# Turning the softmax maxima of all heads at once, and setting the ones rows head by head

**Profile.** One profiled execution on the slowest core, in us unless ns is written; L12 is line 12 of the kernel. 1 busy time (PEld: TensorE's weight loads), 2 busy tenths in 40 slices (PEclk: granted clock), 3 DMA queues, 4 the chain that ended last, 5 costly groups with the idle time before them and its releaser, 6 DMA issues.

```text
span 568.3 us, 7517 instructions; the slowest of 8 cores (561.7 to 568.3 us)
## 1 busy us (share of the span) xinstructions
PE 437.6 (77%) x2552; PEld 287.2 (51%) x2552; DVE 405.6 (71%) x916; ACT 283.2 (50%) x564; POOL 147.6 (26%) x81
## 2 busy tenths in 40 slices
PE   0677789687978797899998564667666869999884
PEld 0234466454654565679884222223222356788763
DVE  6888834625673655136657679999999886898994
ACT  1123254453635344653546565454444234888974
POOL 7600300102130001001101038666567110122234
PEclk9989999987997999999999755988797785999998
DMA  5051800020001400000001537959786000000001
GB/s 124 3 166 26 257 5 1 2 44 13 1 2 26 105 1 1 2 1 2 1 0 12 142 53 177 155 116 160 158 149 74 0 1 1 1 0 2 2 0 37
DMA packets 17237, 28.72 MB, mean 51 GB/s; under 512 B 1496, under 2 KB 5872, under 8 KB 17072
## 3 DMA queue, kind: packets, MB, share of 16 engines
q1 hardware_dynamic: 17200, 28.25, 23.6%
HBM read 24.31 MB, written 0.66 MB: 44 GB/s over the span
## 4 chain that ended last, share of the span: by engine, by line
PE 38%; DVE 22%; issue 19%; ACT 13%; POOL 2%; DMA 2%; SPq 1%; POOLq 0%; DVEq 0%; ACTq 0%
DVE sb_mx L1017 5%; PE ps_wide L675 3%; DVE ps_wide L1197 3%; PE ps_am L693 3%; PE ps_bb L778 3%; PE ps_am L778 3%; PE ps_wide L603 2%; DVE sb_stack L1207 2%; ACT sb_stack L1598 2%; PE ps_wide L661 2%; DMA sb_k_masked<-sb_tmp 2%; ACT sb_stack L1614 2%; PE ps_wide L842 2%; ACT sb_tmp L1476 2%; ACT sb_stack L1599 2%
## 5 line engine op out<-in xcount | busy, mean ns | idle before, releaser
L821 PE MATMUL ps_wide<-sb_stack,sb_first 128*128 128x512 f32 x128 | 75.2, 730 | 34.8 <-DVE sb_stack L1207 34.8
L1727 POOL TENSOR_TENSOR sb_stack<-sb_stack 128x1024 f32<-128x1024 f32 x32 | 74.5, 2353 | 53.5 <-DVE ps_wide L1197 29.0
L821 PEld LDWEIGHTS ps_wide<-sb_stack,sb_first 128*128 128x128 f32 x128 | 27.4, 229 | 80.2 <-DVE sb_stack L1207 60.2
L1476 ACT ACTIVATE sb_tmp<-ps_wide 128x384 f32<-128x384 f32 x92 | 42.9, 490 | 42.4 <-PE ps_wide L679 27.8
L675 PE MATMUL ps_wide<-sb_masks 128*128 128x256 bf16 x128 | 37.4, 292 | 11.4 <-ACT sb_tmp L1476 6.4
L1017 DVE TENSOR_REDUCE sb_mx<-ps_wide 128x2 f32<-128x512 f32 (+1 forms) x48 | 31.0, 685 | 20.0 <-PE ps_wide L650 20.0
L1570 ACT ACTIVATE ps_bb<-sb_tmp,sb_rest 128x255 f32<-128x255 f32 x64 | 27.2, 463 | 30.8 <-DVE ps_wide L1197 30.8
L1687 POOL TENSOR_TENSOR sb_turned<-sb_turned,sb_stack 128x512 f32<-128x512 f32 x16 | 22.0, 1383 | 77.4 <-ACT sb_stack L1614 77.4
L1716 POOL TENSOR_TENSOR sb_rstd<-sb_ve,sb_minus_half 128x4 f32<-128x4 f32 (+1 forms) x10 | 13.0, 1298 | 110.4 <-DVE sb_ve L1313 86.7
L1197 DVE TENSOR_TENSOR_SCAN ps_wide<-ps_am,sb_stack 128x512 f32<-128x512 f32 x32 | 37.8, 1215 | 2.8 <-POOL sb_stack L1727 2.5
L1570 ACT ACTIVATE ps_am<-sb_tmp,sb_rest 128x255 f32<-128x255 f32 x64 | 27.5, 464 | 23.5 <-DVE ps_wide L1197 23.4
(11 more groups left out here) (231 smaller groups left out, 1180.7 us busy)
## 6 DMA issues: line engine op xcount, KB each, us to landing
sb_stack<-bc_scratch SPq DMA_DIRECT2D x32, 256.0 KB, 7.7
sb_res<-bc_scratch SPq DMA_DIRECT2D x16, 256.0 KB, 7.6
sb_tmp<-bc_scratch SPq DMA_DIRECT2D x16, 256.0 KB, 7.2
sb_k_masked<-sb_tmp SPq DMA_DIRECT2D x16, 192.0 KB
sb_gu_raw<-in_gate_up SPq DMA_DIRECT2D x2, 1024.0 KB, 9.3
sb_w_raw<-in_w SPq DMA_DIRECT2D x1, 1024.0 KB, 8.2
sb_attn<-in_attn SPq DMA_DIRECT2D x1, 704.5 KB, 7.1
sb_rest<-in_rest SPq DMA_DIRECT2D x1, 524.5 KB, 6.1
```

Of the source, the lines that this page charges most:

```text
L821: mm(my.wide.buf(("y", chunks[c][0])), ident[:, :], my.hsr.buf(use), start=False, stop=(use[1:] == (NCH - 1, 1)), skip_group_check=True).t ...
L1476: A(my.pr.buf(use), my.wide.buf(use)[:, 0:PROB], ACT.Exp, scale=SCALE).then_inc(my.wide.sem_free(use), 1)
L1727: G(my.dbr.buf(use).rearrange("p (j d t) -> p j d t", j=2, d=ND), my.brow[:, c % ROW_BUFS, :, :].unsqueeze(2).to_broadcast([P, 2, ND, S]), ...
```

**Starting point.**

| what | us |
|---|---|
| median of 3 runs (lowest, highest) | 569.97 (569.5, 570.74) |
| the profiled execution, its own time | 570.09 |
| its span on the slowest core (core 4) | 568.3 |
| spans of the 8 cores | 561.7 to 568.3 |
| TensorE busy in the span | 437.6 (77%) |
| VectorE busy | 405.6 (71%) |
| ScalarE busy | 283.2 (50%) |
| GpSimd busy | 147.6 (26%) |
| 0 to 245 us (attention), TensorE busy | 186.0 |
| 245 to 568 us (the rest), TensorE and VectorE busy | 251.6 and 264.7 |

**Computes.**

```python
# layer 0: causal attention, 16 heads of 8, with rope and projections wq, wk, wv, wo
score = einsum('bhqd,bhkd->bhqk', q, k) / sqrt(8)      # -inf above the diagonal
attn  = softmax(score, axis=-1);  x = (attn @ v) @ wo.T + bo
# layer 0, second block
x = x + attention(layernorm(x))                        # again 16 heads of 8, causal, no rope
x = x + moe(layernorm(x))                              # 8 experts of 256, top 2, gelu
# layer 1
x = x + mamba(layernorm(x))                            # 256 channels, 16 states, scan over 256 steps
x = moe(x)                                             # 16 experts of 128, top 4, gated
```

**Patch.** The maxima of all 16 heads of a sequence are turned by two matmuls, with 32 columns of weights each, into the 32 rows from 96 to 127 of one bank. ScalarE takes the high words of the 32 rows (256 columns), VectorE makes the rows from them, in place in a scratch tile, and the same 32 rows are then copied into all four q groups, two by ScalarE and two by VectorE. Since each group now holds the maxima of all heads, the ones in `ks` are set for each head by itself: 16 transfers of two rows of 2 KB for a pair, out of a shared tile of ones, in place of 4 transfers of two rows of 8 KB; they are issued in the slot of the last zeroing and no longer in the first spread slot, and `take_values` does not wait for them. The five `MERGE` strings are new in all their length; the beginning of two of them is shown.

```diff
 MERGE = {
     "sync": (
-        "1010000010001100100101100111011001110110001100001000010010110001101000100010010010101110001010010001"
+        "1000001000001011011101110110111010000100100111100000101110001100011100000000010011110011111000101010"
...
     "vector": (
-        "1000000101010011101000010101000110110001010001001011010000001000011101001001111101011001101010101011"
+        "0000110001110011010100010001000010011110001001011001010010110011001011010011001001011110101001000100"
...
@@ -238,7 +238,7 @@
     up = [("k", 0), ("k swapped", 0), ("q", 0), ("q swapped", 0)] if a == 0 else [("k", 1), ("q", 1)]
     up += [("spread", a, which, g) for which in "kq" for g in (0, 1)]
     for s in range(NSEQ):
-        up += max_uses(a, s, (0, 1)) + [("mT", a, s, half) for half in range(2)]
+        up += max_uses(a, s, (0, 1)) + [("mT", a, s)]
     return up + [("st", a, s, h) for s in range(NSEQ) for h in range(H)]
 
 
@@ -314,7 +314,6 @@
         self.yhh, self.yhl = yh[:, 0:T], yh[:, T:2 * T]
         self.words = {("k", 0): self.qs[0], ("k", 1): self.qs[1], ("q", 0): self.yhh, ("q", 1): self.yhl}
         self.top_high = yh
-        self.ones = turned[:, T:2 * T]
 
         res = sb("res", [P, 2 * T])
         self.x1, self.xa = (res[:, i * T:(i + 1) * T].rearrange("p (t c) -> p t c", c=C) for i in range(2))
@@ -385,6 +384,7 @@
         self.high_out, self.low_out = signal("high_out"), signal("low_out")
         self.zeroed, self.ones_in, self.masked = signal("zeroed"), signal("ones_in"), signal("masked")
         self.doubled, self.high_top = signal("doubled"), signal("high_top")
+        self.act_tops, self.dve_tops = signal("act_tops"), signal("dve_tops")
         self.acc0_ready, self.base_ready = signal("acc0_ready"), signal("base_ready")
         self.turn_copied, self.low_ready = signal("turn_copied"), signal("low_ready")
         self.exp_ready = signal("exp_ready")
@@ -433,7 +433,7 @@
         conv_w, wx, decay, wout = (t.rearrange("p (d n) -> p d n", d=ND) for t in (conv_w, wx, decay, wout))
         wdt = sb("wdt", [2 * NS + NDT, DIN])
         w2 = sb("w2", [P, E0 * 2, C])
-        with nc.sbuf_tensor("sb_spreads", [P, 4 * P], F32R) as spreads:
+        with nc.sbuf_tensor("sb_spreads", [P, 4 * P], F32R) as spreads, nc.sbuf_tensor("sb_ones", [P, T], F32) as ones:
             spreads_f = spreads[:, :].bitcast(F32)
             spread_by = {word: spreads[:, i * P:(i + 1) * P] for i, word in enumerate(WORD_AT)}
         down = sb("down", [P, E1, C])
@@ -473,6 +473,7 @@
              (experts1_loaded, LOAD_EXPERTS1), (late_loaded, LOAD_LATE), (down_loaded, LOAD_DOWN)))
         high_ready, low_split = sem("high_ready"), sem("low_split")
         half_set, low_set, spreads_ready = sem("half_set"), sem("low_set"), sem("spreads_ready")
+        ones_set = sem("ones_set")
         spread_steps = Signal(sem("spread_steps"))
         consts_ready = sem("consts_ready")
         decay_ready = sem("decay_ready")
@@ -485,14 +486,14 @@
                 for dst, src in loads:
                     sp.dma_start(dst, src).then_inc(loaded, 16)
 
-            def ones(my):
-
-                sp.wait_ge(*my.zeroed.at(ZEROS))
-                sp.wait_ge(*my.steps.at(1))
-                for j in range(4):
-                    rows = slice(TOP + j, TOP + 8, 4)
-                    sp.dma_start(my.ks_f[rows, :].rearrange("p (g j t) -> p g j t", g=HG, t=T)[:, :, j, :],
-                                 my.ones[rows, :].unsqueeze(1).to_broadcast([2, HG, T])).then_inc(my.ones_in.sem, 16)
+            def head_rows(my, n):
+
+                if n == ZEROS - 1:
+                    sp.wait_ge(*my.zeroed.at(ZEROS))
+                    sp.wait_ge(ones_set, 1)
+                for h in range(H) if n == ZEROS - 1 else ():
+                    rows = slice(TOP + h // 4 * 8 + h % 4, TOP + h // 4 * 8 + 8, 4)
+                    sp.dma_start(my.ks_f[rows, h * T:(h + 1) * T], ones[rows, :]).then_inc(my.ones_in.sem, 16)
 
             def mask_heads(my, a):
 
@@ -505,14 +506,13 @@
 
             def spread(my, a, which):
                 if which == "k":
-                    if a == 0:
-                        ones(my)
                     mask_heads(my, a)
 
             def load_down(my):
 
                 if my is pairs[-1]:
                     for pair in pairs:
+                        sp.wait_ge(*pair.ones_in.at(16 * H))
                         for line, g in ((pair.wide, 1), (pair.am, 2), (pair.bb, 3)):
                             sp.wait_ge(*line.filled(("spread", 1, "q", g)))
                     load(LOAD_DOWN, down_loaded)
@@ -568,7 +568,7 @@
                     load(LOAD_EXPERTS1, experts1_loaded)
                     load(LOAD_LATE, late_loaded)
 
-            work = {"spread": spread, "max": late_loads, "route0": load_down, "dbc": dbc, "times": chunk, "store": store}
+            work = {"zero": head_rows, "spread": spread, "max": late_loads, "route0": load_down, "dbc": dbc, "times": chunk, "store": store}
             for n, slot, *which in slots["sync"]:
                 if slot in work:
                     work[slot](pairs[n], *which)
@@ -637,7 +637,7 @@
                     for q in range(HG):
                         pe.wait_ge(*my.bank_line(q).released(("spread", a, "q", q)))
                     pe.wait_ge(*my.masked.at(16 * 4 * (a + 1)))
-                    pe.wait_ge(*my.ones_in.at(16 * 4))
+                    pe.wait_ge(*my.ones_in.at(16 * H))
                 qt, n = (1, S) if g < 2 else (0, P)
                 heads = T // n
                 for j in range(4):
@@ -652,16 +652,14 @@
 
             def max_turn(my, a, s):
 
+                use = ("mT", a, s)
                 pe.wait_ge(*my.doubled.at(NSEQ * a + s + 1))
-                for half in range(2):
-                    use = ("mT", a, s, half)
-                    pe.wait_ge(*my.wide.emptied(use))
-                    for i in range(2):
-                        for t in range(2):
-                            last = mm(my.wide.buf(use)[TOP:TOP + 8, (2 * i + t) * P:(2 * i + t + 1) * P],
-                                      my.mx[:, 2 * s + t, 2 * half + i, :, :].rearrange("p b j -> p (b j)"), ident,
-                                      start=True, stop=True)
-                    last.then_inc(my.wide.sem_full(use), 1)
+                pe.wait_ge(*my.wide.emptied(use))
+                for t in range(2):
+                    last = mm(my.wide.buf(use)[TOP:P, t * P:(t + 1) * P],
+                              my.mx[:, 2 * s + t, :, :, :].rearrange("p g b j -> p (g b j)"), ident,
+                              start=True, stop=True)
+                last.then_inc(my.wide.sem_full(use), 1)
 
             def scores(my, a, s, h):
 
@@ -669,8 +667,8 @@
                 dst = my.wide.buf(use)
                 pe.wait_ge(*my.wide.emptied(use))
                 if h == 0:
-                    for half in range(2):
-                        pe.wait_ge(*my.wide.released(("mT", a, s, half)))
+                    pe.wait_ge(*my.act_tops.at(2 * (NSEQ * a + s + 1)))
+                    pe.wait_ge(*my.dve_tops.at(2 * (NSEQ * a + s + 1)))
                 s0, g = s * S, h // 4
                 mm(dst.rearrange("p (b q) -> p b q", q=S)[:, :, 0:P], identb, mask_kq.unsqueeze(1).to_broadcast([P, 2, P]),
                    start=True, stop=False, skip_group_check=True)
@@ -994,8 +992,6 @@
 
                 use = ("v", a)
                 dve.wait_ge(*my.am.filled(use))
-                if a == 0:
-                    dve.wait_ge(*my.ones_in.at(16 * 4))
                 for t in range(NT):
                     v = my.am.buf(use)[:, t * P:(t + 1) * P].rearrange("p (h d) -> p h d", d=HD)
                     to = my.vaug[:, t, 0:H * (HD + 1)].rearrange("p (h d) -> p h d", d=HD + 1)[:, :, 0:HD]
@@ -1026,19 +1022,16 @@
 
             def top_rows(my, a, s):
 
-                for g in (0, 2):
-                    dve.wait_ge(*my.bank_line(g).released(("spread", a, "q", g)))
+                use, rows, cols = ("mT", a, s), slice(TOP, P), slice(s * S, (s + 1) * S)
                 dve.wait_ge(low_set, 1)
-                rows, cols = slice(TOP, TOP + 8), slice(s * S, (s + 1) * S)
-                for half in range(2):
-                    use = ("mT", a, s, half)
-                    dve.wait_ge(*my.high_top.at(2 * (NSEQ * a + s) + half + 1))
-                    for i in range(2):
-                        at = slice(i * S, (i + 1) * S)
-                        last = V.scalar_tensor_tensor(
-                            out=my.qs[2 * half + i][rows, cols], in0=my.top_high[rows, half * T + i * S:half * T + (i + 1) * S],
-                            scalar=low_rows[rows, 0:1], in1=my.wide.buf(use)[rows, at], op0=ALU.mult, op1=ALU.add)
-                    last.then_inc(my.wide.sem_free(use), 1)
+                dve.wait_ge(*my.high_top.at(NSEQ * a + s + 1))
+                tops = my.top_high[rows, T + s * S:T + (s + 1) * S]
```

(65 more changed lines are left out.)

**Predicted.** The prediction took the attention's chain of waits through the eight turns of the maxima as bounding the end. It counted 7 us of turn saving, zero for the new order and nothing for the ones transfers: 563 us, range 554 to 572.

**Effect.** Change in run time: -1.0%.

The changed kernel takes 563.13 us (median of 6 executions, 562.55 to 564.27) against 569.74 us for the kernel before (median of 6, 567.01 to 570.88). The ratio is 0.990 with an interval of 0.9873 to 0.9928, so it is 6.6 us or 1.0% faster.

The account below looks back on a forecast made before the run.

Parts of the forecast that it names:

- The turn's length: Attention, turn of the maxima: about 2.4 us with handoffs after 3.5 us, 1.1 us shorter, eight times 9 us.
- The passes: TensorE in one turn of the maxima: 4 matmul passes in place of 16, about 0.6 us.
- the high-word instruction: ScalarE in one turn: one instruction with half the columns, between 0.3 and 0.59 us, say 0.4 us.
- The share that counts: Attention: 7 of the 9 us saved over eight turns were counted as gain.
- the discount: Attention: 7 us counted in place of 9 us, as the other pair fills part of a turn.
- The new order: Order of all slots, whole kernel: the large unknown, put at zero, give or take 6 us.
- The ones transfers: Sync queue, attention: sixteen issues cost 11.4 us, through before each pair's masks; counted as nothing.
- The rival that these transfers hold a whole attention back by 10 us: Pair 1's sixteen transfers delay its masks and attention by 10 us, giving 574 us; chance of any slower kernel 0.15.
- VectorE was to lose 7 us of work: VectorE in the turns of the attention: about 0.85 us less work a turn, 7 us in all.

**Why the prediction was right in its sum, and where its terms were off.**

The forecast was 563 us, and the changed kernel takes 563.13 us, 1.0% less than before. The main cause is that the turn of the maxima needs 4 matmul passes of TensorE in place of 16, and that this time lies on the path that sets the end. With the 12 passes put back in each of the eight turns, and nothing else, the kernel took 573.5 us, 10.4 us more, for 10.5 us of added TensorE work; 8.4 us of the 10.4 were lost by the last score matmul of the attention. That was measured in the new order; in the old one the turn was only changed as a whole.

**The turn's length: right.** It was put at 2.4 us after 3.5 us, and the first turn lasts 2.4 us. The passes were put at 0.6 us and took 0.62, the high-word instruction at 0.4 us and took 0.38. The Trainium skill, "TensorE: Matmul & The Clock Gate", section "Step-by-step: what each phase is for", says that the throughput of matmuls goes by the number of columns that stream through, one each cycle. The trace agrees in this: a pass that streams 128 columns against 8 columns of weights and one against 32 take the same 273 ns, and 16 passes in a row take 1.93 us with either. So packing four groups into one set of weights costs nothing in the passes; the load of the weights took 110 ns in place of 90. The Trainium skill, "ScalarE: Activation LUTs", section "Step-by-step: what each stage is for", gives one element a cycle in each lane, 0.833 ns. The trace agrees here too: between 590 ns for 512 columns of 8 rows and 376 ns for 256 columns of 32 rows lie 0.84 ns for each of the 256 columns, with four times the rows making no difference to be seen.

**The share that counts: right in size for the old order.** 7 of 9 us were counted as a gain, since the other pair fills part of a turn. With the new turn and the old order of all slots the kernel took 561.8 us, 7.9 us less than before (6.8 us in a first go of two executions). The reason given for the discount was not seen: in the attention this kernel was 10.1 us ahead (9.3 us in the first go), all of the 9 us and more.

**The new order: the term was right as a sum and wrong as a picture.** It was put at zero, give or take 6 us. The changed kernel and the same kernel in the old order differ by 1.4 us, within their intervals. But this is a sum of two real terms, and that they cancel is luck. Up to the scans the new order helps: with the new order there and the old one from the scans on the kernel took 557.9 us, 3.9 us less than with the old order throughout (561.8 us; 5.2 us less than in its first go, beside which it was run); its first scan starts 4.1 us earlier. From the scans on it hurts: 563.1 us against 557.9 us, 5.3 us. In that stage the scans last up to 127.3 us on a core with the new order and 121.2 us with the old, while GpSimd waits up to 8.7 us at once for broadcast rows on the slowest core and VectorE for GpSimd; that wait is a part of the cost, and the rest was not taken apart.

**Order and turn are not independent.** The forecast added them. The new order with the old turn took 575.8 us, 1.3% more than before, and with the new turn its attention ends 12.4 us earlier than before (last score matmul at 230.1 us in place of 242.6). The old order with the new turn gets 10.1 us of that, the new order with the old turn 2.1 us. In the whole time the turn is worth 7.9 us in the old order; in the new one, put back together with its two halves of 8 rows, it cost 15.3 us, part of which lay behind the scans.

**The ones transfers: no cost, by another way than forecast.** Sixteen issues were put at 11.4 us and took 9.9 us for one pair and 10.2 us for the other. They were to be through before the masks of pair 1. They were not: the masks were ready to go at 43.2 us and were issued at 49.06 us. It cost next to nothing on the path: on the slowest core no matmul of the changed kernel waited for the masks, and 1.8 us at most on another, where the kernel before had 6.8 us of such waits on its slowest core. The new order did this and not the transfers, as with the new order alone these waits are 1.9 us at most too. With the old turn and the new order, setting the ones head by head measured 578.5 us against 575.8 us without; the intervals overlap, so a small cost isn't excluded. The rival that these transfers hold a whole attention back by 10 us fell: the last score matmul moved by 0.8 us between those two.

**What the forecast overrated.** VectorE was to lose 7 us of work. Its turn work did fall by about 7 us (32 instructions of 0.48 us, 15.5 us, against 8 of 0.49 and 16 of 0.29, 8.5 us), yet its busy time fell by only 2.6 us. The rest was used up from the scans on by the new order: up to the first scan VectorE's busy time fell by 5.9 us (median of the cores), and then it rose by 1.0 us in the scans and 2.0 us behind them, in the same number of instructions. Behind the scans the 32 instructions that limit the gated experts' values averaged 521 ns on the slowest core, the longest 1534 ns, where the kernel before had 419 ns and at most 427 ns; single ones of 1.5 us are found on its core 0 too, so they are not new. With the old order from the scans on VectorE was busy for 399.8 us, 5.8 us less than before. It didn't matter for the sum, which took VectorE's saving only through the turn's length.

**What to carry to other kernels.**

Where a small matmul recurs and its stationary side fills few columns, put the groups side by side into one set of weights, and let the consumers share the rows; here TensorE's time in the turn went by the passes (1.93 us for 16 with 8 or with 32 columns of weights). An order of work that was drawn up for one set of durations has to be judged stage by stage: here the same new order gave about 4 us in one stage and lost 5 us in the next, and joining the good half of each gave 557.9 us. And a change of durations should be measured in the old order too, since order and duration do not add.

**What the runs showed of the hardware that was not expected.**

The part after the scans is the same work in all these kernels, and still took 113.1 to 123.1 us on a core. On core 7 of the kernel with the new order alone, the longest, the granted TensorE clock stayed low for the whole stage (columns: window, length, then busy us and count of PE, PEld, DVE, ACT, POOL, then the granted clock):

```profile
480.00:500.00 20.00, 19.27 (x103) 16.96 (x104) 17.53 (x38) 16.07 (x34) 2.55 (x2) 0.87 0.00 1
500.00:520.00 20.00, 17.38 (x91) 15.11 (x90) 15.31 (x33) 14.80 (x34) 3.09 (x3) 0.81 0.00 1
520.00:540.00 20.00, 20.00 (x108) 18.01 (x108) 14.76 (x33) 16.21 (x36) 7.04 (x6) 0.81 0.00 1
```

In the changed kernel, the same core in that stage:

```profile
470.00:490.00 20.00, 19.12 (x115) 16.30 (x115) 16.95 (x36) 16.79 (x34) 2.63 (x2) 1.00 0.00 1
490.00:510.00 20.00, 16.93 (x102) 14.50 (x102) 17.71 (x40) 16.56 (x39) 3.56 (x3) 1.00 0.00 1
510.00:530.00 20.00, 18.44 (x112) 15.87 (x110) 18.87 (x40) 16.49 (x38) 6.64 (x6) 1.00 0.01 2
```

TensorE was as busy or busier in the slow one (17.4 to 20.0 of 20 us, against 16.9 to 19.1) and did fewer matmuls (91 to 108 against 102 to 115). The part took 123.1 us there and 115.4 us here.

One execution shows both clocks side by side. In the kernel with the turn put back, core 1 and core 5 (one on each die) from 500 to 540 us:

```profile
500.00:520.00 20.00, 16.93 (x102) 14.47 (x101) 17.70 (x40) 16.59 (x38) 3.84 (x4) 1.00 0.00 1
520.00:540.00 20.00, 18.23 (x112) 15.66 (x110) 18.91 (x40) 16.50 (x38) 6.34 (x6) 1.00 0.00 1
```

```profile
500.00:520.00 20.00, 17.38 (x90) 15.00 (x89) 15.72 (x35) 14.80 (x35) 2.57 (x2) 0.81 0.00 0
520.00:540.00 20.00, 20.00 (x109) 18.10 (x108) 14.45 (x31) 16.92 (x38) 7.55 (x6) 0.81 0.01 2
```

All four cores of the first die have 1.00 there and all four of the second 0.81, and the part after the scans took 114.2 to 117.1 us on the first and 121.2 to 122.8 us on the second. So the same code in the same execution lost some 4 to 9 us where the clock was 0.81. The 0.81 is a steady value: on core 7 of the kernel with the new order alone every stretch of 2 us from 500 to 508 us shows it. It needn't take in a whole die: in that execution cores 6 and 7 had 0.81 from 490 to 560 us, while cores 4 and 5 of the same die had 1.00 from 490 to 530 us. What makes the clock fall on one core and not on another, with both pairs at work on each, these runs don't show.

In these profiled executions this adds to the stages behind the scans, which is why the start of the last score matmul was read beside the whole times. It doesn't explain the medians of the slower kernels as a whole: other executions of the new order alone took 575.8 and 580.3 us with mean clocks of 0.90 and more on every core.
